# Expert attention of the first pair moved forward in a two-layer cross-attention and expert kernel

## The chip, the cores and the metric

The kernel runs on the 8 NeuronCores of one Trainium2 chip. Each core has its own 4 of the 32 batches and all weights; the cores don't exchange anything. The metric is the device time in microseconds of the slowest core. Each core has a matrix engine (TensorE, PE in the rows), a vector engine (VectorE, DVE), an activation engine (ScalarE, ACT), a general engine (GpSimd, POOL) and a queue of transfers (SyncE, SP). Each engine works through its own instruction list in order and waits on semaphores.

## The reference

```python
# x: (32, 128, 128), ctx_768: (32, 77, 96), all float32
x = x + _L0_xattn_ref(_layernorm(x), ctx_768, ...)   # 16 heads of 64, keys and values from ctx_768
x = x + _L0_ffn_ref(_layernorm(x), ...)              # router: top 4 of 16 experts, plus a shared one
x = x + _L1_xattn_ref(_layernorm(x), ctx_768, ...)   # as the first, other weights
x = x + _L1_ffn_ref(_layernorm(x), ...)

def _L1_ffn_ref(x, ...):                             # the part that the change moves
    q, k, v = x @ Wq + bq, x @ Wk + bk, x @ Wv + bv
    attn = softmax(einsum('bqh,bkh->bqk', q, k) / sqrt(H))
    x = x + einsum('bqk,bkh->bqh', attn, v) @ Wo + bo
    gates = softmax(x @ Wg + bg)                     # 8 experts, all of them used
    hmid = relu(einsum('bsh,ehd->bsed', x, W1) + b1)
    eout = einsum('bsed,edh->bseh', hmid, W2) + b2
    return x + einsum('bse,bseh->bsh', gates, eout)
```

## The kernel before

Matmuls in full precision are done as three products of rounded parts (`split3`: high by high, high by low, low by high), so each operand has a high part, which ACT rounds while it copies, and a low part, which DVE or POOL subtracts. The transposes and the smaller matmuls take float32 as it is.

A core's 4 batches form two pairs. Cross-attention goes by items: an item is one batch with 8 of the 16 heads, 8 items (0 to 7) per layer, the first pair's items 0 to 3, then the second pair's. `slot(L, k, ...)` stands in each engine's program and interleaves three stages: slot k does the scores and the softmax of item k, the normalisation of item k - 1 on POOL, and for item k - 2 the transposes of its weights (`weights_T`), the product with the values (`attended`) and the copy of that (oT). When all four heads' groups of a batch are there, `projected(L, b, halves)` multiplies oT with Wo in two halves of 4 matmuls, and DVE adds the result to x (`updated(L, b)`). `fill` is what is put between for the next stage. The layer-1 code is `x1_fill` on PE and DVE, `x1_before` and `x1_after` on ACT.

Behind the last slot, k = 8, stands `f1_start`, which holds the rest of the cross-attention of the last items mixed with the experts' own attention of the first pair (pair 0: `f1_tokens_T(0)`, `f1_qk(0)`, `f1_v(0)`, `f1_scores(0)`, `f1_weights_T(0)`, `f1_attended(0)`, `f1_hidden_T(0)`). Then `f1` runs the experts: 32 steps, each an up-projection `f1_up(s)` and a down-projection `f1_down(s)`. The first 16 work on one pair at a time, and the experts' attention of the second pair is laid between them. On ACT `w_hi(n)` rounds the n-th piece of the expert weights, and POOL's `w_lo` (later DVE's) makes its low part. `keep_f1_clock(6)` is six matmuls whose result nobody reads.

What sets the order is the code itself: each engine's program lists its steps by hand. The PSUM memory has 8 banks that are shared out by tables (`BANK1`, `WO_BANK`); a bank is freed by a wait on the step that read it last. On lines: PE's `projected` is L590 of the profile, `attended` L560, `weights_T` L540, `f1_tokens_T` L870, `f1_v` L894, `f1_scores` L902, `f1_weights_T` L908, `f1_attended` L915, `f1_hidden_T` L921, `keep_f1_clock` L1006 and all `split3` matmuls L80 to L82. On ACT the exponentials of an item are L1125, its two pT copies L1131, an oT copy L1136, `w_hi` L1097, `f1_exps` L1313, a relu L1342 and its rounding `f1_hi` L1349. On DVE `updated` is L1501, `f1_maxima` L1730 and `f1_hidden_lo` L1749.

Of the kernel before, what the change touches and what calls it, by code (L numbers as in the profile page):

```python
# [95 lines left out]
def attended_on_act(L, j):  # L96

    return L == 1 and j != ITEMS - 2

# [70 lines left out]
def network(nc, a, out):  # L170
    with ExitStack() as ctx:
# [165 lines left out]
        WO_SLOTS = {5: (0,), 6: (1,), 9: (2, 3)}  # L337

        def pair_ps(b):

            return ps[:, b * BANK:(b + 2) * BANK].rearrange("p (h c) -> p h c", h=2)[:, :, 0:KW].rearrange("p h (b k) -> p h b k", b=NB)
# [76 lines left out]
        def _(pe):  # L418
# [145 lines left out]
            def projected(L, b, halves=(0, 1)):  # L564

                S = X[L]
                if halves == (1,):

                    pe.wait_ge(S["oT_sb"], second_half(b) + 1)
                    projected_half(L, b, 1)  # L570
                    return
                if b == 0:
                    pe.wait_ge(LD["wo0"] if L == 0 else LD["wo1"], 32)

                pe.wait_ge(S["oT_sb"], second_half(b) + 1 if 1 in halves or WO_BANK[b] == 6 else second_half(b) - 1)

                if b == 1:
                    pe.wait_ge(S["x_upd"], b)
                elif b % PAIR == 1:
                    pass  # L580
                elif L == 0:
                    pe.wait_ge(*((S["v_sb"], 8), (F["gate_sb"], 1))[b // PAIR])
                else:
                    pe.wait_ge(M["t_sb"], 3)
                for half in halves:
                    projected_half(L, b, half)

            def projected_half(L, b, half):
                for c in range(HALF * half, HALF * (half + 1)):
                    last = T.matmul(bank(WO_BANK[b], P, P), oT[:, c, b % PAIR], wo[L][:, c * P:(c + 1) * P], start=c == 0, stop=c == NCH - 1)  # L590
                if half == 1:
                    last.then_inc(X[L]["wo_psum"], 1)

            def slot(L, k, fill):


                if 2 <= k < ITEMS + 2:
                    weights_T(L, k - 2)
                if k < ITEMS:
                    scores(L, k)  # L600
                fill(k, True)
                if k == ITEMS + 1:

                    projected(L, 2, (0,))
                if 2 <= k < ITEMS + 2:
                    attended(L, k - 2)
                for b in WO_SLOTS.get(k, ()):
                    projected(L, b, (1,) if b == 2 else (0, 1))
                fill(k, False)
# [217 lines left out]
            def x1_fill(k, ahead):  # L827
# [12 lines left out]
                if ahead:  # L840
                    if k == 8:
                        f1_tokens_T(0)
                        projected(1, 2, (0,))
                    return
                if k == 4:
# [3 lines left out]
                if k == 3:  # L849
# [5 lines left out]
                    T.transpose(bank(7, P, P, 2 * P), bv1[:], ident[:]).then_inc(M["t_psum"], 1)  # L855
                if k == 8:
                    f1_qk(0)
                    f1_v(0)

# [13 lines left out]
            def f1_qk(pr):  # L873
# [3 lines left out]
                if pr == 0:  # L877
                    pe.wait_ge(M["qk_hi"], 1)
                    pe.wait_ge(M["by_pool"], 1)

                    pe.wait_ge(X[1]["sub"], ITEMS)
                else:

                    pe.wait_ge(X[1]["x_upd"], NB)
                ts = slice(pr * PW, (pr + 1) * PW)
                split3(T, bank(BANK1["q"][pr], P, PW), qk_h[:, 0:P], qk_l[:, 0:P], xh[:, ts], xl[:, ts])
                split3(T, bank(BANK1["k"][pr], P, PW, PW), qk_h[:, P:], qk_l[:, P:], xh[:, ts], xl[:, ts]).then_inc(M["qk_psum"], 1)

# [102 lines left out]
            def f1_start():  # L991

                weights_T(1, ITEMS - 1)
                f1_scores(0)
                attended(1, ITEMS - 1)
                projected(1, 2, (1,))
                f1_weights_T(0)
                projected(1, 3, (0,))
                f1_attended(0)
                projected(1, 3, (1,))  # L1000
                f1_hidden_T(0)
                keep_f1_clock(6)

# [4 lines left out]
            def f1():  # L1008

                f1_up(0)  # L1010
                f1_logits(0)
                f1_up(1)
                f1_tokens_T(1)
                f1_up(2)
                f1_qk(1)
                f1_down(0)
                f1_v(1)
# [72 lines left out]
        def _(act):  # L1090
# [47 lines left out]
            def slot(L, k, before_exp, after_exp):  # L1138
# [3 lines left out]
                if (L, k) == (1, 1):  # L1142
                    weights_T(1, 0)
                if 2 <= k < ITEMS + 2 and attended_on_act(L, k - 2):
                    attended(L, k - 2)
                if k < ITEMS:
                    exps(L, k)
# [113 lines left out]
            def x1_before(k):  # L1261
# [14 lines left out]
                if k < ITEMS - 1:  # L1276
                    w_hi(k)

            def x1_after(k):
                if k == 0:  # L1280
                    keys(1, 7, KEYS1_BANK[7])
                    values(1, 6, values_bank(1, 6))
                    values(1, 7, values_bank(1, 7))
                if k == 8:
                    f1_tokens(0)
                    w_hi(7)
                    f1_tokens_sb(0)
                    f1_queries(0)

# [60 lines left out]

            def f1_start():
                weights_T(1, ITEMS - 1)
                w_hi(8)
                f1_exps(0)
                attended(1, ITEMS - 1)
                w_hi(9)
                f1_weights_T(0)
                f1_hidden(0)
                f1_hidden_sb(0)

            def f1():
                f1_relu(0)
                f1_tokens(1)
                f1_hi(0)
                f1_relu(1)
                f1_tokens_sb(1)
                f1_gate_exps(0)
                f1_relu(2)
                f1_queries(1)
                f1_hi(2)  # L1370
# [66 lines left out]
        def _(dve):  # L1437
# [60 lines left out]
            def updated(L, b):  # L1498
                dve.wait_ge(X[L]["wo_psum"], b + 1)
                dve.wait_ge(X[L]["bo_added"], b // PAIR + 1)  # L1500
                V.tensor_tensor(xb(b), xb(b), bank(WO_BANK[b], P, P), ALU.add).then_inc(X[L]["x_upd"], 1)  # L1501

            def slot(L, k, fill):
# [8 lines left out]
                if (L, k) == (1, 1):  # L1512
                    keys_lo(1, 7, KEYS1_BANK[7])
                if k < ITEMS and (L, k) != (0, 1):
                    maxima(L, k)
# [267 lines left out]
            def x1_fill(k, ahead):  # L1783
                if ahead:
                    if k == 0:
                        keys_lo(1, 6, KEYS1_BANK[6])
                    if k == 7:
                        normalise(3, 0)
                    if k == 8:
                        f1_tokens_lo(0)  # L1790
                    return
# [4 lines left out]
                if k == 6:  # L1796
                    moments(3, 0, (X[1]["x_upd"], PAIR))
                if k == 8:
                    f1_keys()
                    f1_values(0)  # L1800

            def f1_start():
                f1_maxima(0)
                f1_softmax(0)
                updated(1, 2)
                f1_hidden(0)
# [3 lines left out]
            def f1():  # L1810
                f1_hidden_lo(0)
                normalise(3, 1)
                f1_gate_maxima(0)
                f1_tokens_lo(1)
                f1_lo(0)
                f1_lo(1)
# [224 lines left out]
```

## Time and profile before

| | us |
|---|---|
| median of 3 runs | 206.25 (205.62 to 206.29) |
| the profiled execution | 205.14 |
| its span on the slowest core, first to last instruction | 203.4 |
| spans of the other cores | 201.7 to 203.1 |
| PE busy | 191.6 |
| DVE busy | 155.2 |
| ACT busy | 130.3 |
| POOL busy | 72.8 |

The span is what one core needs from its first to its last instruction; the time of the execution has a little around it. An engine's busy time is the sum of its instructions' times. A matmul's end is modelled, and consecutive matmuls overlap in the rows, so for PE the starts tell more than the durations.

### The profile page before, as it was taken

How to read it: one execution, taken by the hardware profiler on the slowest of the kernel's cores; microseconds unless marked ns; L12 is line 12 of the kernel's file. 1: busy time of each engine (PE TensorE's matmuls, PEld its weight loads, DVE VectorE, ACT ScalarE, POOL GpSimd, SP SyncE). 2: the span in 40 equal slices, each digit the busy share in tenths (PEclk: the TensorE clock that was granted, in tenths of full speed). 3: DMA queues.
4: the chain of work that ended last, by engine and by line, in shares of the span. 5: the costliest groups of instructions: out<-in, count | busy, mean ns of one | idle time of the engine just before them, and what ended most of it. 6: DMA issues, size and time to landing. Idle time of an engine off the chain costs nothing.

```text
span 203.4 us, 3871 instructions; the slowest of 8 cores (201.7 to 203.4 us)
## 1 busy us (share of the span) xinstructions
PE 191.6 (94%) x1376; PEld 157.3 (77%) x1376; DVE 155.2 (76%) x329; ACT 130.3 (64%) x252; POOL 72.8 (36%) x93
## 2 busy tenths in 40 slices
PE   7788989999999998999998999999999999999994
PEld 2477867789989895666875889888998979887773
DVE  0277978787784899886789786774587888999984
ACT  2266947565570679683667886566399789866630
POOL 0012545255240103643406968585200006432220
PEclk9999999999999999999999999999999999999999
DMA  5999741000033000000042203303403008100001
GB/s 85 244 255 210 187 141 49 2 0 5 0 103 106 0 3 0 0 0 2 16 92 83 91 24 94 101 7 103 106 0 104 5 4 231 79 0 2 0 0 52
DMA packets 16565, 13.15 MB, mean 65 GB/s; under 512 B 3625, under 2 KB 14451, under 8 KB 16419
## 3 DMA queue, kind: packets, MB, share of 16 engines
q1 hardware_dynamic: 16547, 12.91, 24.4%
q8 instruction: 11, 0.18, 0.4%
q14 instruction: 7, 0.06, 0.1%
HBM read 12.63 MB, written 0.28 MB: 63 GB/s over the span
## 4 chain that ended last, share of the span: by engine, by line
PE 68%; DVE 15%; ACT 7%; DMA 3%; issue 3%; POOL 2%; SPq 1%; DVEq 0%
PE banks L80 13%; PE banks L81 11%; PE banks L82 11%; PE banks L590 7%; PE banks L560 7%; PE banks L540 6%; DMA ctx_raw<-in_ctx 3%; DVE kp_l L1536 2%; PE banks L484 2%; DVE x_prob L1483 2%; PE banks L651 1%; DVE x_mx L1476 1%; ACT x_pT L1131 1%; DVE f_w_l L1702 1%; PE banks L471 1%
## 5 line engine op out<-in xcount | busy, mean ns | idle before, releaser
L1921 POOL TENSOR_TENSOR x_prob<-x_prob,x_ri 128x308 f32<-128x308 f32 x32 | 21.7, 699 | 26.4 <-DVE x_ri L1491 26.3
L1342 ACT ACTIVATE f_h<-banks,f_cols 128x256 f32<-128x256 f32 (+1 forms) x48 | 24.5, 547 | 6.7 <-PE banks L82 5.9
L1781 DVE TENSOR_TENSOR f_hl<-f_h,f_hh 128x512 fp32r<-128x512 f32 x32 | 22.8, 722 | 3.1 <-ACT f_hh L1349 1.7
L2003 POOL TENSOR_TENSOR f_acc<-f_acc,f_part 128x256 f32<-128x256 f32 (+1 forms) x10 | 11.4, 1141 | 35.2 <-ACT f_acc L1395 19.4
L1131 ACT COPY x_pT<-banks 77x512 f32<-77x512 f32 x32 | 17.1, 582 | 8.0 <-PE banks L540 7.8
L80 PE MATMUL banks<-f_hh,f_w_h 128*128 128x256 f32 (+1 forms) x58 | 20.7, 356 | 1.1 <-POOL f_hl L1952 0.5
L80 PE MATMUL banks<-xh,f_w_h 128*128 128x256 f32 (+1 forms) x58 | 20.4, 352 | 0.6 <-ACT f_h L1208 0.4
L81 PE MATMUL banks<-xl,f_w_h 128*128 128x256 f32 (+1 forms) x58 | 19.3, 334 | 0.0
L81 PE MATMUL banks<-f_hl,f_w_h 128*128 128x256 f32 (+1 forms) x58 | 19.3, 332 | 0.0
L82 PE MATMUL banks<-f_hh,f_w_l 128*128 128x256 f32 (+1 forms) x58 | 19.2, 331 | 0.0
L82 PE MATMUL banks<-xh,f_w_l 128*128 128x256 f32 (+1 forms) x58 | 19.2, 331 | 0.0
L540 PE MATMUL banks<-ident,x_prob 128*77 128x128 f32 x128 | 17.5, 276 | 1.6 <-POOL x_prob L1921 1.4
L560 PE MATMUL banks<-x_pT,v 77*64 77x128 f32 x256 | 17.5, 279 | 0.5 <-ACT x_pT L1131 0.5
L540 PEld LDWEIGHTS banks<-ident,x_prob 128*77 128x77 f32 x128 | 14.5, 147 | 4.1 <-POOL x_prob L1921 3.6
L560 PEld LDWEIGHTS banks<-x_pT,v 77*64 77x64 f32 x256 | 13.6, 136 | 4.1 <-issue 2.1
L590 PE MATMUL banks<-wo,x_oT 128*128 128x128 f32 x128 | 16.5, 280 | 0.0
L1476 DVE TENSOR_REDUCE x_mx<-banks 128x8 f32<-128x616 f32 x16 | 12.5, 784 | 4.5 <-PE banks L82 4.5
L590 PEld LDWEIGHTS banks<-wo,x_oT 128*128 128x128 f32 x128 | 15.1, 192 | 1.0 <-issue 1.0
L80 PEld LDWEIGHTS banks<-f_hh,f_w_h 128*128 128x128 f32 x58 | 10.9, 188 | 6.3 <-issue 2.0
L1489 DVE TENSOR_REDUCE x_rs<-x_prob 128x8 f32<-128x616 f32 x16 | 12.5, 783 | 2.8 <-ACT x_prob L1125 2.7
L1125 ACT ACTIVATE x_prob<-x_prob 128x616 f32<-128x616 f32 x16 | 11.5, 718 | 4.6 <-DVE x_prob L1483 4.5
L1116 ACT CAST kp_h<-banks 128x616 fp32r<-128x616 f32 x16 | 10.8, 677 | 5.0 <-PE banks L82 4.9
(234 smaller groups left out, 491.7 us busy)
## 6 DMA issues: line engine op xcount, KB each, us to landing
raw<-in_L_ffn_W SPq DMA_DIRECT2D x8, 512.0 KB, 4.4
wo<-in_L_xattn_Wo SPq DMA_DIRECT2D x2, 512.0 KB, 7.8
f_gb<-gates_by_expert SPq DMA_DIRECT2D x2, 512.0 KB, 5.6
f_gb<-gates_by_expert SPq DMA_DIRECT2D x1, 1024.0 KB, 8.7
raw<-in_L_xattn_Wv SPq DMA_DIRECT2D x2, 384.0 KB, 6.4
raw<-in_L_xattn_Wq SPq DMA_DIRECT2D x2, 256.0 KB, 5.9
f_h<-in_L_ffn_up_w SPq DMA_DIRECT2D x1, 512.0 KB, 8.5
f_h<-in_L_ffn_down_w SPq DMA_DIRECT2D x1, 512.0 KB, 5.8
```

The costliest lines, as they stand in the source:

```text
L80: pe.matmul(out, a_hi, b_hi, start=first, stop=False)
L81: pe.matmul(out, a_hi, b_lo, start=False, stop=False)
L82: return pe.matmul(out, a_lo, b_hi, start=False, stop=last)
L540: last = T.transpose(bank(4 + odd, NK, P, m * P), prob[:, j % 3, HALF * odd + m], ident[:])
L560: last = T.matmul(ps[DH * odd:DH * (odd + 1), at:at + P], v[:, b, h * DH:(h + 1) * DH], pT[:, j % 2, HALF * odd + m], start=True, stop=True)
L590: last = T.matmul(bank(WO_BANK[b], P, P), oT[:, c, b % PAIR], wo[L][:, c * P:(c + 1) * P], start=c == 0, stop=c == NCH - 1)
L1131: S_.copy(pT[:, j % 2, HALF * odd:HALF * (odd + 1)].rearrange("k m t -> k (m t)"), bank(4 + odd, NK, BANK)).then_inc(X[L]["t_sb"], 1)
L1342: last = S_.activation(h1[:, s % RING1, hs], bank(s % 2, P, hs.stop - hs.start, hs.start), ACT.Relu, bias=cols[:, c:c + 1])
L1476: x_steps[L].link(V.tensor_reduce(mx[:, j % 2].rearrange("p (o m) -> p o m", o=2), sim_ps(j), AX_X, ALU.max))
L1489: x_steps[L].link(V.tensor_reduce(rs[:, j % 2], prob[:, j % 3], AX_X, ALU.add))
L1781: V.tensor_tensor(hl1[:, b], h1[:, b], hh1[:, b].bitcast(F32), ALU.subtract).then_inc(M["h_lo"], 1)
L1921: G.tensor_tensor(prob[:, j % 3, hs], prob[:, j % 3, hs], ri[:, j % 2, hs].unsqueeze(2).broadcast_to([P, HALF, NK]), ALU.mult).then_inc(X[ ...
```

## The change

No work is added or taken away but five of the six `keep_f1_clock` matmuls and the engine of one copy; steps are put in another order, on three engines.

- Slot 6: `projected(1, 1)` goes ahead of `attended(1, 4)` on PE, and the exponentials of item 6 go ahead of the oT copy of item 4 on ACT.
- Slots 7 and 8: `normalise(3, 0)` goes ahead of item 7's maxima on DVE, `f1_tokens_T(0)` to the end of slot 7, its cast ahead of the oT copy of item 5 on ACT; `f1_qk(0)`, `f1_scores(0)` and the softmax of the pair come ahead of the transposes of item 7; `f1_v(0)` goes behind these.
- The oT copy of item 6 goes from DVE to ACT.
- `f1_start`: `attended(1, 7)` and `f1_attended(0)` stand ahead of `projected(1, 3)`, whose halves lie on either side of `f1_hidden_T(0)`. Its PSUM bank is 4 instead of 6, so that its first half no longer waits for the oT copy of item 7.
- `f1`: `f1_tokens_T(1)` moves behind `f1_up(2)`, `f1_qk(1)` behind `f1_down(0)`, with the matching steps on ACT and DVE.

```diff
 def attended_on_act(L, j):
-    return L == 1 and j != ITEMS - 2
+    return L == 1
...
+        def wo_ps(L, b):
+            return bank(4, P, P) if (L, b) == (1, 3) else bank(WO_BANK[b], P, P)
...
-                pe.wait_ge(S["oT_sb"], second_half(b) + 1 if 1 in halves or WO_BANK[b] == 6 else second_half(b) - 1)
+                pe.wait_ge(S["oT_sb"], second_half(b) + 1 if 1 in halves or (L, WO_BANK[b]) == (0, 6) else second_half(b) - 1)
...
@@ PE, slot @@
+                if (L, k) == (1, 6):
+                    projected(1, 1)
                 if 2 <= k < ITEMS + 2:
                     attended(L, k - 2)
...
@@ PE, x1_fill @@
                     if k == 8:
-                        f1_tokens_T(0)
+                        f1_qk(0)
                         projected(1, 2, (0,))
+                        f1_scores(0)
...
-                if k == 8:
-                    f1_qk(0)
-                    f1_v(0)
+                if k == 7:
+                    f1_tokens_T(0)
...
@@ PE, f1_start @@
                 weights_T(1, ITEMS - 1)
-                f1_scores(0)
-                attended(1, ITEMS - 1)
+                f1_v(0)
                 projected(1, 2, (1,))
                 f1_weights_T(0)
+                attended(1, ITEMS - 1)
+                f1_attended(0)
                 projected(1, 3, (0,))
-                f1_attended(0)
+                f1_hidden_T(0)
                 projected(1, 3, (1,))
-                f1_hidden_T(0)
-                keep_f1_clock(6)
+                keep_f1_clock(1)
...
@@ PE, f1 @@
                 f1_up(1)
+                f1_up(2)
                 f1_tokens_T(1)
-                f1_up(2)
+                f1_down(0)
                 f1_qk(1)
-                f1_down(0)
...
@@ ACT, x1_before, x1_after @@
+                if k == 7:
+                    f1_tokens(0)
+                if k == 8:
+                    f1_tokens_sb(0)
+                    f1_queries(0)
+                    f1_exps(0)
...
-                if k == 8:
-                    f1_tokens(0)
-                    w_hi(7)
-                    f1_tokens_sb(0)
-                    f1_queries(0)
...
@@ ACT, f1_start @@
+                w_hi(7)
                 weights_T(1, ITEMS - 1)
                 w_hi(8)
-                f1_exps(0)
                 attended(1, ITEMS - 1)
+                f1_weights_T(0)
                 w_hi(9)
-                f1_weights_T(0)
                 f1_hidden(0)
...
@@ ACT, f1 @@
                 f1_relu(0)
-                f1_tokens(1)
                 f1_hi(0)
                 f1_relu(1)
-                f1_tokens_sb(1)
                 f1_gate_exps(0)
                 f1_relu(2)
+                f1_tokens(1)
+                f1_tokens_sb(1)
...
@@ DVE, slot, x1_fill, f1_start, f1 @@
+                if (L, k) == (1, 7):
+                    normalise(3, 0)
...
                     if k == 7:
-                        normalise(3, 0)
+                        f1_tokens_lo(0)
                     if k == 8:
-                        f1_tokens_lo(0)
+                        f1_keys()
+                        f1_maxima(0)
...
-                f1_maxima(0)
                 f1_softmax(0)
+                f1_values(0)
                 updated(1, 2)
...
                 f1_hidden_lo(0)
+                f1_gate_maxima(0)
                 normalise(3, 1)
-                f1_gate_maxima(0)
+                f1_lo(0)
                 f1_tokens_lo(1)
-                f1_lo(0)
```

PE from the transposes of item 7 to the first up-projection, before (ident and x_prob are `weights_T`, x_pT and v `attended`, wo and x_oT `projected`; f_vo is `f1_v`, f_kT and f_qT `f1_scores`, f_att `f1_weights_T`, f_attT `f1_attended`, xn `f1_hidden_T`):

```order
L540 MATMUL banks<-ident,x_prob 77x128 x8
L902 MATMUL banks<-f_kT,f_qT 128x128 x2
L560 MATMUL banks<-x_pT,v 64x128 x8
L590 MATMUL banks<-wo,x_oT 128x128 x4
L908 MATMUL banks<-ident,f_att 128x128 x2
L590 MATMUL banks<-wo,x_oT 128x128 x4
L915 MATMUL banks<-f_v,f_attT 128x128 x2
L590 MATMUL banks<-wo,x_oT 128x128 x4
L921 MATMUL banks<-ident,xn 128x128 x2
L1006 MATMUL banks<-f_w_h 128x512 x6
```

And the same stretch of PE now:

```order
L544 MATMUL banks<-ident,x_prob 77x128 x8
L905 MATMUL banks<-f_vo,xT 128x128 x2
L597 MATMUL banks<-wo,x_oT 128x128 x4
L919 MATMUL banks<-ident,f_att 128x128 x2
L564 MATMUL banks<-x_pT,v 64x128 x8
L926 MATMUL banks<-f_v,f_attT 128x128 x2
L597 MATMUL banks<-wo,x_oT 128x128 x4
L932 MATMUL banks<-ident,xn 128x128 x2
L597 MATMUL banks<-wo,x_oT 128x128 x4
L1017 MATMUL banks<-f_w_h 128x512
```

The product of item 7 moved behind the transposes of the expert attention's weights, directly ahead of `f1_attended(0)`, and the projection's last half moved behind `f1_hidden_T(0)`.

ACT in slot 8 and `f1_start`, before, from the pT copies of item 6 to the copy of the expert attention's weights (f_w_h is `w_hi`, f_qT the queries, f_att the exponentials, f_attT the copy of the weights):

```order
L1131 COPY x_pT<-banks 77x512 x2
L1293 CAST xh<-banks 128x256
L1097 CAST f_w_h<-raw 128x512
L1298 COPY xT<-banks 128x256
L1304 ACTIVATE f_qT<-banks,f_cols 128x256
L1131 COPY x_pT<-banks 77x512 x2
L1097 CAST f_w_h<-raw 128x512
L1313 ACTIVATE f_att<-f_att 128x256
L1136 COPY x_oT<-banks 128x4x128
L1097 CAST f_w_h<-raw 128x512
L1317 COPY f_attT<-banks 128x256
```

And ACT now, from behind the cast of the tokens, in slot 7, to the same copy:

```order
L1147 COPY x_oT<-banks 128x4x128
L1136 ACTIVATE x_prob<-x_prob 128x616
L1142 COPY x_pT<-banks 77x512 x2
L1312 COPY xT<-banks 128x256
L1318 ACTIVATE f_qT<-banks,f_cols 128x256
L1327 ACTIVATE f_att<-f_att 128x256
L1147 COPY x_oT<-banks 128x4x128
L1108 CAST f_w_h<-raw 128x512
L1142 COPY x_pT<-banks 77x512 x2
L1108 CAST f_w_h<-raw 128x512
L1147 COPY x_oT<-banks 128x4x128
L1331 COPY f_attT<-banks 128x256
```

The exponentials of the expert attention, the oT copy of item 6 and a rounding of weights now stand ahead of the second pT copies, those of item 7.

ACT at the start of the experts, before (f_h is a relu, f_hh its rounding, xh and xT the second pair's tokens, f_gates the gate's exponentials):

```order
L1342 ACTIVATE f_h<-banks,f_cols 128x256 x2
L1293 CAST xh<-banks 128x256
L1349 CAST f_hh<-f_h 128x512
L1342 ACTIVATE f_h<-banks,f_cols 128x256 x2
L1298 COPY xT<-banks 128x256
L1332 ACTIVATE f_gates<-f_gates 128x16
L1342 ACTIVATE f_h<-banks,f_cols 128x256 x2
L1304 ACTIVATE f_qT<-banks,f_cols 128x256
```

And the same place on ACT now:

```order
L1356 ACTIVATE f_h<-banks,f_cols 128x256 x2
L1363 CAST f_hh<-f_h 128x512
L1356 ACTIVATE f_h<-banks,f_cols 128x256 x2
L1346 ACTIVATE f_gates<-f_gates 128x16
L1356 ACTIVATE f_h<-banks,f_cols 128x256 x2
L1307 CAST xh<-banks 128x256
L1312 COPY xT<-banks 128x256
L1318 ACTIVATE f_qT<-banks,f_cols 128x256
```

The cast of the second pair's tokens moved from behind the first relu to behind the third.

## Rows read from the trace of the kernel before

**Rows 1.** The page's first part: busy time, share and instructions of each engine.

```profile
PE 191.6 (94%) x1376; PEld 157.3 (77%) x1376; DVE 155.2 (76%) x329; ACT 130.3 (64%) x252; POOL 72.8 (36%) x93
```

**Rows 2.** Timeline, PE: start, duration, line, operation, shapes, count, idle before.

```profile
130.47 1.09 PE L560 MATMUL banks<-x_pT,v 77*64 77x128 f32 x16
...
136.47 1.04 PE L540 MATMUL banks<-ident,x_prob 128*77 128x128 f32 x8
137.34 0.61 PE L902 MATMUL banks<-f_kT,f_qT 128*128 128x128 f32 x4
138.22 1.09 PE L560 MATMUL banks<-x_pT,v 77*64 77x128 f32 x16 [0.27 <-ACT x_pT L1131]
...
141.66 0.61 PE L915 MATMUL banks<-f_v,f_attT 128*128 128x128 f32 x4
142.10 1.06 PE L590 MATMUL banks<-wo,x_oT 128*128 128x128 f32 x8
143.00 0.38 PE L921 MATMUL banks<-ident,xn 128*128 128x128 f32 x2
143.13 1.65 PE L1006 MATMUL banks<-f_w_h 128*128 128x512 f32 x6
144.69 0.36 PE L80 MATMUL banks<-xh,f_w_h 128*128 128x256 f32 x1
```

**Rows 3.** Timeline, ACT, slot 8 to the experts.

```profile
132.39 0.72 ACT L1125 ACTIVATE x_prob<-x_prob 128x616 f32<-128x616 f32 x1 [0.19 <-DVE x_prob L1483]
133.01 1.05 ACT L1131 COPY x_pT<-banks 77x512 f32<-77x512 f32 x2
...
134.22 0.63 ACT L1097 CAST f_w_h<-raw 128x512 fp32r<-128x512 f32 x1
...
138.91 0.42 ACT L1313 ACTIVATE f_att<-f_att 128x256 f32<-128x256 f32 x1 [0.22 <-DVE f_att L1731]
139.36 0.59 ACT L1136 COPY x_oT<-banks 128x512 f32<-128x512 f32 x1
...
143.41 0.37 ACT L1322 CAST xh<-banks 128x256 fp32r<-128x256 f32 x1 [2.08 <-PE banks L921]
```

**Rows 4.** Timeline, DVE, slot 6 to the experts.

```profile
128.85 0.29 DVE L1501 TENSOR_TENSOR x<-x,banks 128x128 f32<-128x128 f32 x1 [1.37 <-PE banks L590]
...
137.99 0.42 DVE L1730 TENSOR_REDUCE f_smax<-banks 128x2 f32<-128x256 f32 x1 [0.90 <-PE banks L902]
...
143.20 0.29 DVE L1501 TENSOR_TENSOR x<-x,banks 128x128 f32<-128x128 f32 x1 [0.47 <-PE banks L590]
...
144.20 0.39 DVE L1749 TENSOR_TENSOR xl<-banks,xh 128x256 fp32r<-128x256 f32 x1
```

**Rows 5.** Timeline, PE, in the experts: f1_qk(1) and f1_v(1).

```profile
148.00 0.36 PE L80 MATMUL banks<-xh,f_qk_h 128*128 128x256 f32 x1 [0.25 <-issue]
...
149.55 0.61 PE L894 MATMUL banks<-f_vo,xT 128*128 128x128 f32 x4
```

**Rows 6.** Timeline, ACT, the first steps of the experts.

```profile
145.68 0.84 ACT L1342 ACTIVATE f_h<-banks,f_cols 128x256 f32<-128x256 f32 x2 [0.68 <-PE banks L82]
...
147.34 0.62 ACT L1349 CAST f_hh<-f_h 128x512 fp32r<-128x512 f32 x1
147.86 0.84 ACT L1342 ACTIVATE f_h<-banks,f_cols 128x256 f32<-128x256 f32 x2
148.58 0.38 ACT L1298 COPY xT<-banks 128x256 f32<-128x256 f32 x1
...
148.95 0.85 ACT L1342 ACTIVATE f_h<-banks,f_cols 128x256 f32<-128x256 f32 x2
```

**Rows 7.** Timeline, PE, the start of the kernel: matmuls of 512 columns.

```profile
1.46 3.59 PE L425 MATMUL banks<-xT 128*128 128x512 bf16 x8 [1.46 <-DVE xT L1862]
...
5.40 1.03 PE L425 MATMUL banks<-xT 128*128 128x512 bf16 x4
```

**Rows 8.** Busy time by stretch: us of PE, PEld, DVE, ACT, POOL; granted clock; DMA.

```profile
200.00:204.00 4.00, 0.65 (x4) 0.45 (x4) 0.73 (x2) 0.00 (x0) 0.00 (x0) 0.91 0.22 66
```

More of the change, by code:

```diff
@@ L588, in projected_half, with projected_part @@
             def projected_half(L, b, half):
-                for c in range(HALF * half, HALF * (half + 1)):
-                    last = T.matmul(bank(WO_BANK[b], P, P), oT[:, c, b % PAIR], wo[L][:, c * P:(c + 1) * P], start=c == 0, stop=c == NCH - 1)
-                if half == 1:
+                projected_part(L, b, HALF * half, HALF * (half + 1))
+            def projected_part(L, b, c0, c1):
+                for c in range(c0, c1):
+                    last = T.matmul(wo_ps(L, b), oT[:, c, b % PAIR], wo[L][:, c * P:(c + 1) * P], start=c == 0, stop=c == NCH - 1)
+                if c1 == NCH:
                     last.then_inc(X[L]["wo_psum"], 1)
@@ L607, in slot @@
                 for b in WO_SLOTS.get(k, ()):
-                    projected(L, b, (1,) if b == 2 else (0, 1))
+                    if (L, k) != (1, 6):
+                        projected(L, b, (1,) if b == 2 else (0, 1))
                 fill(k, False)
@@ L879, in f1_qk @@
                     pe.wait_ge(M["by_pool"], 1)
-                    pe.wait_ge(X[1]["sub"], ITEMS)
+                    pe.wait_ge(X[1]["sub"], ITEMS - 1)
                 else:
@@ L886, in f1_qk @@
                 split3(T, bank(BANK1["q"][pr], P, PW), qk_h[:, 0:P], qk_l[:, 0:P], xh[:, ts], xl[:, ts])
+                if pr == 0:
+                    pe.wait_ge(X[1]["sub"], ITEMS)
                 split3(T, bank(BANK1["k"][pr], P, PW, PW), qk_h[:, P:], qk_l[:, P:], xh[:, ts], xl[:, ts]).then_inc(M["qk_psum"], 1)
@@ L1143, in slot @@
                     weights_T(1, 0)
+                if (L, k) == (1, 6):
+                    exps(L, k)
                 if 2 <= k < ITEMS + 2 and attended_on_act(L, k - 2):
                     attended(L, k - 2)
-                if k < ITEMS:
+                if k < ITEMS and (L, k) != (1, 6):
                     exps(L, k)
@@ L1500, in updated @@
                 dve.wait_ge(X[L]["bo_added"], b // PAIR + 1)
-                V.tensor_tensor(xb(b), xb(b), bank(WO_BANK[b], P, P), ALU.add).then_inc(X[L]["x_upd"], 1)
+                V.tensor_tensor(xb(b), xb(b), wo_ps(L, b), ALU.add).then_inc(X[L]["x_upd"], 1)
             def slot(L, k, fill):
@@ L1797, in x1_fill @@
                     moments(3, 0, (X[1]["x_upd"], PAIR))
-                if k == 8:
-                    f1_keys()
-                    f1_values(0)
             def f1_start():
-                f1_maxima(0)
                 f1_softmax(0)
+                f1_values(0)
                 updated(1, 2)
```

## The prediction

> **What bounds the kernel now.** I read the page first: TensorE (PE) is busy for 191.6 of 203.4 us [rows 1]. Then I read the timelines of the four engines from 124 us on, where the change begins, and looked for PE rows that do not follow each other and for the row that releases the late one. From 144.69 us, where the first up-projection of the experts starts [rows 2], PE is almost gapless until its last matmuls. So the end of the kernel follows from two numbers: when f1_up(0) starts, and how much PE stands in the first steps behind it. Everything further back keeps its order and is paced by PE; I take it as shifted, not changed.
>
> What holds f1_up(0) now: the second half of projected(1, 3) starts at 142.10, and f1_up(0) 2.59 later, at 144.69 [rows 2]. Between them DVE does updated(1, 3) at 143.20, two pairs of statistics behind it, and only then the low part of the tokens, at 144.20, though the cast that this needs ran at 143.41 [rows 3, 4]. The six matmuls of keep_f1_clock (143.13, 1.65 us) fill PE during that wait [rows 2]; they compute nothing that is used.
>
> **The change, step by step.** All times are on the clock of the profiled execution. An engine's next row starts about 0.1 before the end of the last one: 132.39 + 0.72 is 133.11, the next starts at 133.01 [rows 3]; a release to another engine takes about 0.05.
>
> *Slots 6 and 7.* projected(1, 1) goes ahead of attended(1, 4), a PE stretch of about 1.0 us. Its update on DVE, which waits for PE at 128.85 [rows 4], comes that much earlier, and with it the statistics, POOL's power and the normalised tokens, which DVE now writes ahead of the last maxima. So f1_tokens_T(0) can run right behind attended(1, 5), which starts at 130.47 and takes 1.0 [rows 2]: at 131.5. The tokens are then not late for anything; what is late next is ScalarE (ACT).
>
> *ACT, slots 7 and 8.* The cast of the tokens follows the transposes by 0.41 (143.00 to 143.41 [rows 2, 3]): 131.9. In the new order ACT then does, one behind the other, the cast (0.3), the oT copy of item 5 (0.5, from 0.59 less the overlap), exps(7) (0.6, 132.39 to 133.01), the two pT copies of item 6 (0.95, from 1.05), xT (0.3) and the queries (0.5) [rows 3]. That is 3.15 us: the queries are ready at 135.0. On PE this leaves two pauses, 0.25 in front of f1_qk(0) (DVE's low part, about 0.4 behind a cast and 0.4 long) and 0.5 in front of f1_scores(0).
>
> *Scores to weights.* f1_scores(0) at 135.0; the maxima 0.65 later (137.34 to 137.99), the exponentials 0.92 after those (137.99 to 138.91) [rows 2 to 4]: 136.6. PE has meanwhile done attended(1, 6) and comes to the transposes of item 7 at 136.5, as it did before (136.47 [rows 2]).
>
> *Item 7.* Here I see the loss. In front of the pT copies of item 7, ACT now has f1_exps(0) (136.6, 0.3), the oT copy of item 6 (0.5), which DVE did before, and w_hi(7) (0.6, the row at 134.22, where it filled a pause [rows 3]). The copies start at 138.0 and end at 139.05, so attended(1, 7) starts at 139.1, against 138.22 [rows 2]. Its oT copy follows 1.14 later (138.22 to 139.36 [rows 2, 3]), at 140.25; and the copy of the expert attention's weights, for which the transposes were finished about 139.1, stands behind that in ACT's queue: 140.75 to 141.1. PE finishes attended(1, 7) at 140.15 and has f1_attended(0) next, which needs that copy: **PE stands for 1.0 us**, to 141.15.
>
> *To the first up-projection.* From 141.15: f1_attended(0) 0.44 (141.66 to 142.10), projected(1, 3)'s first half 0.9 (142.10 to 143.00), f1_hidden_T(0) 0.15 (143.00 to 143.13 [rows 2]), then the second half at 142.65, against 142.10. The 2.59 us from there to f1_up(0) stay, since DVE's order (update, statistics, low part) is the same: 145.25 against 144.69, **+0.55**. The cast of the hidden tokens is now early (about 142.9), but DVE reaches it no sooner. Five keep_f1_clock matmuls less are worth nothing, as PE waits there anyhow.
>
> *Inside the experts.* Before, f1_tokens_T(1) stood behind f1_up(1), its cast on ACT ahead of everything that is slow, and f1_qk(1) started at 148.00, 3.31 after f1_up(0), following a pause of 0.25; f1_v(1) started at 149.55, 4.86 after it [rows 2, 5]. Now ACT does relu(0) (0.99 after f1_up(0): 144.69 to 145.68), 0.72 each for a relu (147.86 to 148.58), hi(0) 0.52 (147.34 to 147.86), relu(1) 0.72, the gate's exponentials 0.1 (a copy of the tokens and they take 0.37 together, 148.58 to 148.95) and relu(2) 0.72, and only then the cast [rows 2, 6]: 0.99 + 0.72 + 0.52 + 0.72 + 0.1 + 0.72 = 3.77 after f1_up(0). DVE's low part ends 0.8 later, so f1_qk(1) starts at 4.65; it takes 0.78 (it and f1_down(0) take 1.55 together, 148.00 to 149.55), and f1_v(1) starts at 5.43 instead of 4.86. f1_down(0), which now goes ahead of it, covers 0.77 from about 3.15, so PE stands near 0.3 before it and 0.7 behind it, where it stood 0.4 in all: **+0.57**. The next steps (f1_scores(1), the gates) take their data from this one and follow.
>
> *Edits at nothing.* The last projection in bank 4 takes the wait for the oT copy of item 7 off its first half, which in the new order starts after that copy anyway; if it did not, it would cost the 0.5 of one copy. DVE loses an oT copy of 0.7 us at a place where it waits. Earlier normalise(3, 0) stands ahead of maxima(7) but ends with the scores of item 7. POOL's low part of piece 7 comes some 3 us later, since w_hi(7) does (134.22, 137.4); behind it stands the bias of the hidden tokens, needed only at 141.8, and on SP's queue the load of weight unit 6, which nobody reads until the second half of the experts; if that cover went, it would cost PE up to those 3.
>
> **Sum.** +0.55 + 0.57 = +1.1 us. The profiled execution took 205.14 for a span of 203.4; it becomes 206.25. It lies 1.1 below the median of the runs shown, 206.25, so I add the difference to the median: **207.3**.
>
> **Rivals.**
> (a) *Only one of the two losses stands* (+0.55), because PE's pauses in the experts are made up further back, or because ACT is less backed up in slot 8 than I add. For it: a pause inside the experts needs to be made up only where PE still waits for something that is not paced by PE. Against: DVE and ACT there wait for PE. 206.8, within 0.3%, which is about what a measurement of this kernel can tell from no change.
> (b) *It is faster*: the point is how early PE comes to the transposes of item 7. If ACT were not backed up in slot 8, the two pauses of 0.25 and 0.5 in front of it would go, and f1_up(0) would start 0.75 sooner than summed, at 144.5, 0.2 ahead of now; if the cast of the second tokens also found ACT free, PE would lose neither the 0.57 nor the 0.4 it stands there now. Together 0.6 faster: 205.65. It decides from about 0.75 us less work on ACT between 131.9 and 135.0. For it: the exponentials of the first pair come 2.3 us earlier than now (136.6, 138.91), and the normalised tokens are early. Against it: ACT's order is fixed, and the pause of 1.0 in front of f1_attended(0) does not depend on any of this, since the copy that it waits for stands behind the oT copy of item 7 (1.14 + 0.5 + 0.4 after attended(1, 7) starts, which itself takes 1.0).
> (c) *The clock falls.* Where six matmuls kept PE busy there is one, and by my times PE stands 1.0 and then 1.4 us out of five. At the start of the kernel eight matmuls of 512 columns take 3.59, the next four 1.03 [rows 7]: half speed costs 3.59 - 8 x 0.26 = 1.5 us before it is regained. Together with the sum +2.6: 208.9. Against it: the one stretch with a lower granted clock in this trace is the last, 0.91 over 4 us in which PE worked for 0.65 [rows 8]; the pauses here are less than half of that.
> The Trainium skill ("TensorE: Matmul & The Clock Gate", Part 1) holds that half speed is TensorE's resting state and that pausing brings it back, which speaks against cutting these matmuls; by that rule the time would be that of (c), and the trace's last row agrees with it in kind.
> (d) *The reordering changes nothing that is measured*: the slower front is absorbed whole, 206.3. For it there is only the pause pattern of other cores, which I cannot see from one.
>
> **How the numbers follow.** Forecast 0.52, (a) 0.18, (b) 0.11, (c) 0.08, (d) 0.11. Slower by over 0.3% is the forecast, (c) and a little of (a): 0.63. Faster is (b): 0.11. Within 0.3% is the rest: 0.26. The range reaches from (b), 205.6, to a pause of 1.0 us more than summed, 208.2; outside lie (c) and the half of (b) that would come out lower still.
>
> **What would show it.** Right: f1_attended(0) released by ACT's copy of the weights with about 1 us of PE idle before it; attended(1, 7) near 2.6 us after the start of the transposes of item 7 instead of 1.75; f1_up(0) about 2.6 after the second half of projected(1, 3); f1_qk(1) about 4.65 after f1_up(0), released by DVE. Wrong: PE gapless between item 7's transposes and f1_hidden_T(0), or f1_v(1) less than 5 us after f1_up(0). A granted clock under 1.00 between 140 and 150 us would be (c).

## The result, and the profile after

The changed kernel takes 207.2 us (median of 13 runs, 206.46 to 209.29), the kernel before 205.62 (median of 13 runs, the 3 shown at first and 10 taken beside it). The ratio is 1.0095 with an interval of [1.007, 1.012]: slower by 0.7 to 1.2%, that is by 1.4 to 2.5 us. The ratio leaves out one slow run of before (219.61 us) and is not the quotient of the two medians above. The prediction said 207.3 on a median of 206.25, so about +1.1 us: right in sign and in the time, but the close agreement in the time is in part luck, a median of before that was 0.6 too high; the loss itself is larger than the one predicted.

The page's first part, busy time, share and instructions, of the slowest core after (against [rows 1]):

```profile
PE 191.2 (92%) x1371; PEld 156.8 (76%) x1371; DVE 155.0 (75%) x328; ACT 130.9 (63%) x253; POOL 72.7 (35%) x93
```

PE does the same work less five `keep_f1_clock` matmuls, so what was lost is time in which PE stands idle. The spans and granted clocks of two cores after:

```profile
core 3: 207.5 us, clock 0.992
...
core 5: 205.3 us, clock 1.000
```

Core 3 was late at the kernel's start in this one execution, before anything that the change touches (it begins the scores of item 6 at 127.38, core 5 at 125.25), so I read core 5, the core of the rows before. The comparison starts where the steps are still the same: at the scores of item 6, the first `kp_h` matmul behind the projection of slot 5, at 124.71 before and 125.25 after. **A row of after less 0.54 is on the clock of before.** From that point on, all 8 cores of a kernel agree within 0.1 us on each stretch, so one profile tells steps of 0.1 us apart, which the times cannot.

Timeline, PE, after, from slot 7 to the experts (start, duration, line, operation, shapes, count, idle before and its releaser; the answers to [rows 2]):

```profile
131.98 0.44 PE L880 MATMUL banks<-ident,xn 128*128 128x128 f32 x2
...
133.68 0.36 PE L80 MATMUL banks<-xh,f_qk_h 128*128 128x256 f32 x1 [0.39 <-issue]
...
135.65 0.71 PE L913 MATMUL banks<-f_kT,f_qT 128*128 128x128 f32 x4
...
137.32 1.10 PE L544 MATMUL banks<-ident,x_prob 128*77 128x128 f32 x8
138.25 0.61 PE L905 MATMUL banks<-f_vo,xT 128*128 128x128 f32 x4
138.70 1.06 PE L597 MATMUL banks<-wo,x_oT 128*128 128x128 f32 x8
139.59 0.38 PE L919 MATMUL banks<-ident,f_att 128*128 128x128 f32 x2
139.90 1.09 PE L564 MATMUL banks<-x_pT,v 77*64 77x128 f32 x16
141.96 0.71 PE L926 MATMUL banks<-f_v,f_attT 128*128 128x128 f32 x4 [0.96 <-ACT f_attT L1331]
142.51 1.06 PE L597 MATMUL banks<-wo,x_oT 128*128 128x128 f32 x8
143.40 0.38 PE L932 MATMUL banks<-ident,xn 128*128 128x128 f32 x2
143.62 1.06 PE L597 MATMUL banks<-wo,x_oT 128*128 128x128 f32 x8
144.43 0.48 PE L1017 MATMUL banks<-f_w_h 128*128 128x512 f32 x1
146.21 0.36 PE L80 MATMUL banks<-xh,f_w_h 128*128 128x256 f32 x1 [1.30 <-issue]
```

Two pauses stand out where [rows 2] has none: 0.96 ahead of f1_attended(0), released by ACT, and 1.30 ahead of f1_up(0). f1_up(0) starts 20.96 after the scores of item 6, before 19.98: +0.98. What ACT and DVE do in these pauses (timelines, after; against [rows 3] and [rows 4]):

```profile
138.62 1.06 ACT L1142 COPY x_pT<-banks 77x512 f32<-77x512 f32 x2
139.58 0.63 ACT L1108 CAST f_w_h<-raw 128x512 fp32r<-128x512 f32 x1
141.04 0.59 ACT L1147 COPY x_oT<-banks 128x512 f32<-128x512 f32 x1 [0.84 <-PE banks L564]
141.53 0.38 ACT L1331 COPY f_attT<-banks 128x256 f32<-128x256 f32 x1
...
143.82 0.37 ACT L1336 CAST xh<-banks 128x256 fp32r<-128x256 f32 x1 [1.40 <-PE banks L932]
```

```profile
144.71 0.29 DVE L1515 TENSOR_TENSOR x<-x,banks 128x128 f32<-128x128 f32 x1 [1.58 <-PE banks L597]
145.03 0.49 DVE L1462 BATCH_NORM_STATS2 bn<-x 128x6 f32<-128x128 f32 x2
145.56 0.25 DVE L1465 BATCH_NORM_AGGREGATE mv<-bn 128x2 f32<-128x6 f32 x2
145.72 0.39 DVE L1765 TENSOR_TENSOR xl<-banks,xh 128x256 fp32r<-128x256 f32 x1
```

ACT stands idle for 0.84 before the oT copy of item 7, with the copy of the weights behind it, whose data (PE L919, 139.59) is long there. DVE has the cast of the hidden tokens from 144.19 on (143.82 + 0.37), but first waits for PE, updates, and takes the statistics.

Timelines, PE and then ACT, after, at the start of the experts (against [rows 5] and [rows 6]):

```profile
149.47 0.39 PE L80 MATMUL banks<-f_hh,f_w_h 128*128 128x256 f32 x1 [0.18 <-DVE f_hl L1797]
...
151.09 0.36 PE L80 MATMUL banks<-xh,f_qk_h 128*128 128x256 f32 x1 [0.63 <-ACT xh L1307]
...
151.87 0.61 PE L905 MATMUL banks<-f_vo,xT 128*128 128x128 f32 x4
```

```profile
147.20 0.84 ACT L1356 ACTIVATE f_h<-banks,f_cols 128x256 f32<-128x256 f32 x2 [0.68 <-PE banks L82]
148.07 0.62 ACT L1363 CAST f_hh<-f_h 128x512 fp32r<-128x512 f32 x1
148.60 0.83 ACT L1356 ACTIVATE f_h<-banks,f_cols 128x256 f32<-128x256 f32 x2
149.32 0.21 ACT L1346 ACTIVATE f_gates<-f_gates 128x16 f32<-128x16 f32 x1
149.43 0.84 ACT L1356 ACTIVATE f_h<-banks,f_cols 128x256 f32<-128x256 f32 x2
150.14 0.39 ACT L1307 CAST xh<-banks 128x256 fp32r<-128x256 f32 x1
```

The cast of the second tokens starts 3.93 after f1_up(0) and f1_v(1) 5.66, before 4.86.

### The profile page after: what moved, and what is told of

Same layout as the page of the kernel before. It is cut to its first block, busy times and chain, and to the rows that moved or that the text cites. A ratio compares the mean times of both kernels' runs of the same rounds, so it can differ in the third digit from the quotient of the medians.

```text
span 207.5 us, 3861 instructions; the slowest of 8 cores (203.1 to 207.5 us)
## 1 busy us (share of the span) xinstructions
PE 191.2 (92%) x1371; PEld 156.8 (76%) x1371; DVE 155.0 (75%) x328; ACT 130.9 (63%) x253; POOL 72.7 (35%) x93
## 4 chain that ended last, share of the span: by engine, by line
PE 68%; DVE 12%; ACT 10%; DMA 4%; issue 3%; POOL 1%; SPq 1%; ACTq 0%; DVEq 0%
PE banks L80 13%; PE banks L81 11%; PE banks L82 11%; PE banks L564 8%; PE banks L597 7%; PE banks L544 6%; DMA ctx_raw<-in_ctx 4%; ACT f_h L1356 2%; DVE kp_l L1552 2%; PE banks L488 2%; ACT x_pT L1142 2%; DVE x_prob L1497 2%; PE banks L661 1%; DVE x_mx L1490 1%; PE banks L475 1%
```

## The experiments

The table has the same stretches for every kernel, read from each profile as above (us): from the scores of item 6 to f1_up(0), from f1_up(0) to f1_v(1), from f1_up(0) to the transposes of the gate weights of the first pair (`f1_gates_T(0)`, behind f1_v(1) in either order), from those to the start of PE's last group of matmuls, and the whole (the first, third and fourth of these together). "By steps" is 1 plus the difference of the whole to that of before, divided by 205.6; "by times" is the measured ratio to before, with its interval.

| kernel | to f1_up(0) | to f1_v(1) | to f1_gates_T(0) | to the last | whole | by steps | by times |
|---|---|---|---|---|---|---|---|
| before | 19.98 | 4.86 | 6.47 | 47.97 | 74.43 | 1 | 1 |
| after | 20.96 | 5.66 | 7.30 | 47.58 | 75.85 | 1.0069 | 1.0095 [1.007, 1.012] |
| e1_front_only | 20.97 | 4.86 | 6.47 | 47.58 | 75.02 | 1.0029 | 1.0032 [0.9996, 1.0067] |
| e2_experts_only | 19.99 | 5.66 | 7.30 | 47.97 | 75.26 | 1.0040 | 1.0049 [1.0018, 1.008] |
| e3_weights_copy_first | 19.94 | 5.67 | 7.31 | 47.60 | 74.85 | 1.0020 | 1.0025 [0.9992, 1.0058] |
| e4_low_part_first | 19.51 | 5.66 | 7.30 | 47.61 | 74.42 | 1.0000 | 0.9985 [0.9955, 1.0014] |
| e7_w7_behind | 20.97 | 5.66 | 7.30 | 47.60 | 75.88 | 1.0071 | 1.0068 [1.0044, 1.0091] |
| e10_ot6_on_dve | 21.37 | 5.66 | 7.30 | 47.97 | 76.63 | 1.0107 | 1.0118 [1.0054, 1.0183] |
| e12_tokens_ahead | 20.97 | 4.93 | 6.57 | 47.59 | 75.13 | 1.0034 | 1.0026 [0.9999, 1.0053] |
| e13_one_more_dve | 20.97 | 5.67 | 7.31 | 47.96 | 76.25 | 1.0089 | one run |
| e14_pool_waits | 20.89 | 5.66 | 7.30 | 47.60 | 75.80 | 1.0067 | one run |
| e11_three_moves | 18.48 | 5.00 | 6.65 | 47.59 | 72.70 | 0.9916 | 0.9929 [0.9904, 0.9953] |

The ratio by steps lies in the interval of the times for all of them but after itself, where the steps give 1.0069 and the interval begins at 1.007; e7, whose steps are those of after, gave 1.0068. I take +1.42 us as the change's own loss: +0.98 up to f1_up(0), +0.83 in the first experts, -0.39 behind them.

**The two halves apart.** e1 puts the experts' order of before back into after (on PE and DVE as on ACT, shown here); e2 makes that reordering alone, in before.

```diff
                 f1_relu(0)
+                f1_tokens(1)
                 f1_hi(0)
                 f1_relu(1)
+                f1_tokens_sb(1)
                 f1_gate_exps(0)
                 f1_relu(2)
-                f1_tokens(1)
-                f1_tokens_sb(1)
                 f1_queries(1)
```

> The changed kernel with the first steps of the experts (the order of f1 on PE, ACT and DVE) put back as before; the moved front stays. Two losses that add up: f1_up(0) stays about 1.0 us later than in the kernel before, f1_v(1) comes 4.86 after f1_up(0) again instead of 5.66, so the time is about 1.0 us above before (ratio 1.005), some 0.8 below the changed kernel. Rival, all of the loss lies in the front and the experts' pauses are made up further back: no difference from the changed kernel, ratio 1.0095. Rival, the clock: the time stays at the changed kernel's and a granted clock under 1.00 shows at 145 to 150 us.

> The kernel before with only the first steps of the experts in the new order (f1 on PE, ACT and DVE). Two losses that add up: f1_up(0) as before, f1_v(1) 5.6 to 5.7 after it instead of 4.86, the time about 0.8 us above before (ratio 1.004). Rival, the new order of the experts costs only behind the late front (its second tokens come late there): no difference from before, ratio 1.000.

Measured 1.0032 and 1.0049. The interval of e1 reaches just below 1, so it is the steps that tell the halves apart: in e1 f1_up(0) is as late as after and the experts are as before; in e2 the reverse. The two losses are independent and add up (0.59 and 0.83 of the whole make the 1.42 of after), which rival (a) denied. What neither expectation had: e1's last stretch is 47.58, not 47.97.

**Which queue holds f1_attended(0).** e3 moves one line on ACT, the copy of the weights ahead of the oT copy of item 7:

```diff
                 w_hi(8)
-                attended(1, ITEMS - 1)
                 f1_weights_T(0)
+                attended(1, ITEMS - 1)
                 w_hi(9)
```

> The changed kernel with one ACT step moved: the copy of the expert attention's weights goes ahead of the oT copy of item 7 instead of behind it. If PE's pause in front of f1_attended(0) is on the path: it goes (0.96 in the trace), the second half of projected(1, 3) and f1_up(0) come about 0.95 sooner, and the time is about 0.95 us below the changed kernel (ratio to before 1.005). Rival, something else holds f1_up(0) (the statistics or ACT): f1_up(0) stays and the time is that of the changed kernel, 1.0095.

f1_up(0) came 1.02 sooner (19.94 for 20.96): the whole pause of 0.96 was this place in the queue. e7 takes the rounding `w_hi(7)` from ahead of the pT copies of item 7, which the prediction counted among what makes attended(1, 7) late:

```diff
             def f1_start():
-                w_hi(7)
                 weights_T(1, ITEMS - 1)
+                w_hi(7)
                 w_hi(8)
```

> The changed kernel with w_hi(7) behind the pT copies of item 7 on ACT instead of ahead of them. If PE is not waiting for these copies (in the trace it starts attended(1, 7) 0.04 behind its own transposes): the copies come 0.5 sooner, f1_attended(0) and f1_up(0) do not move by more than 0.1, ratio 1.009. Rival, the rounding of weights in front of the copies is the loss of the front: f1_up(0) about 0.5 us sooner, ratio 1.007.

Nothing moved. Timelines, ACT and then PE, of e7:

```profile
136.23 1.06 ACT L1142 COPY x_pT<-banks 77x512 f32<-77x512 f32 x2
```

```profile
137.72 0.38 PE L919 MATMUL banks<-ident,f_att 128*128 128x128 f32 x2
138.03 1.09 PE L564 MATMUL banks<-x_pT,v 77*64 77x128 f32 x16
140.08 0.71 PE L926 MATMUL banks<-f_v,f_attT 128*128 128x128 f32 x4 [0.96 <-ACT f_attT L1331]
```

The copies end at 137.29 and attended(1, 7) starts at 138.03, right behind the step ahead of it on PE. So attended(1, 7) is where it is because the new order puts three PE steps between the transposes of item 7 and it, not because ACT is backed up.

**Who makes the low part late.** e4 moves the low part of the hidden tokens, on DVE, ahead of updated(1, 3):

```diff
                 f1_hidden(0)
+                f1_hidden_lo(0)
                 updated(1, 3)
 ...
             def f1():
-                f1_hidden_lo(0)
                 f1_gate_maxima(0)
```

> The changed kernel with one DVE step moved: the low part of the hidden tokens (f1_hidden_lo(0)) goes ahead of updated(1, 3) and the statistics. If DVE's order holds f1_up(0): PE's wait in front of f1_up(0) (1.3 in the trace) goes, f1_up(0) starts about 0.3 behind the end of projected(1, 3), and the time is 1.2 to 1.4 us below the changed kernel (ratio to before 1.003 to 1.004). Rival, the second pair's tokens, which are no sooner, take it back in the experts: f1_up(0) sooner by 1.3 but f1_v(1) later after it by as much, no gain, 1.0095.

f1_up(0) 1.45 sooner (19.51), 0.9985 [0.9955, 1.0014] against before. This delay was in before too, under the six `keep_f1_clock` matmuls; the change left it and took its filling away.

**The experts.** e12 changes one line on ACT, the cast of the second tokens ahead of the third relu:

```diff
                 f1_gate_exps(0)
-                f1_relu(2)
                 f1_tokens(1)
+                f1_relu(2)
```

> The changed kernel with one ACT step moved: the cast of the second pair's tokens goes ahead of relu(2) instead of behind it; all orders on PE and DVE stay. If ACT's backlog is what makes f1_qk(1) late: the cast starts 0.7 sooner, f1_qk(1) runs right behind f1_down(0), f1_v(1) about 4.9 after f1_up(0) instead of 5.66, the time 0.7 to 0.8 us below the changed kernel (ratio to before 1.0055 to 1.006). Rival, the exchange of f1_qk(1) and f1_down(0) on PE itself costs it: f1_v(1) stays near 5.6, ratio 1.0095.

f1_v(1) came at 4.93 instead of 5.66: one relu's place is worth 0.73 of the 0.80.

**The oT copy of item 6.** e10 gives it back to DVE:

```diff
-    return L == 1
+    return L == 1 and j != ITEMS - 2
```

> The changed kernel with the oT copy of item 6 on DVE again. The copy then stands in front of the sums of the first pair's softmax on DVE, and ACT has 0.5 less in front of item 7's pT copies: f1_up(0) within 0.2 of the changed kernel. From the transposes of the first gates to the last matmul PE took 47.97 us on every core in the kernel before and 47.58 with the moved front. If that 0.4 hangs on how many instructions DVE has had by then (one less without this copy), it comes back here: 47.95, ratio 1.011. Rival, it hangs on something else of the front: 47.58, ratio 1.0095.

f1_up(0) came 0.41 later than after, not within 0.2. Timelines of e10, PE (the transposes of the first pair's weights), POOL and DVE:

```profile
139.02 0.44 PE L919 MATMUL banks<-ident,f_att 128*128 128x128 f32 x2 [0.18 <-DVE f_att L1754]
...
137.41 1.28 POOL L1928 TENSOR_TENSOR f_w_l<-raw,f_w_h 128x512 fp32r<-128x512 f32 x1 [1.82 <-ACT f_w_h L1108]
...
137.77 1.19 DVE L1754 TENSOR_TENSOR f_att<-f_att,f_sinv 128x256 f32<-128x256 f32 x1
```

In the new order DVE does the first pair's softmax at that place, and PE now waits for its last step, the multiplication f_att. The copy ahead of it makes that step start only 0.27 later than after (13.44 for 13.17 behind the scores of item 6). But it takes 1.19 where it took 0.42 after, beside a low part on POOL that starts 0.48 sooner, since ACT, without the copy, rounds piece 7 sooner. With 0.42 it would have ended before PE came to the transposes (14.34 after), so by these rows the long multiplication, and not the copy's own time, is what PE waits for; this was read and not tried. In this order the copy was better on ACT, by 0.78 of the whole.

**The gain behind the experts' start.** In e1, as in after, the last stretch was 0.39 shorter than in before. It sits at one row, the low part of the hidden activations of step 6. Timelines, ACT and DVE, of before, of e1, and of e13, which is after with one memset more in DVE's list, 23 us ahead of this row, whose data nobody uses at that time:

```profile
158.89 0.62 ACT L1349 CAST f_hh<-f_h 128x512 fp32r<-128x512 f32 x1
...
159.96 0.69 DVE L1781 TENSOR_TENSOR f_hl<-f_h,f_hh 128x512 fp32r<-128x512 f32 x1 [0.78 <-PE banks L82]
```

```profile
159.80 0.62 ACT L1363 CAST f_hh<-f_h 128x512 fp32r<-128x512 f32 x1
...
160.53 0.69 DVE L1797 TENSOR_TENSOR f_hl<-f_h,f_hh 128x512 fp32r<-128x512 f32 x1 [0.43 <-ACT f_hh L1363]
```

```profile
160.78 0.62 ACT L1363 CAST f_hh<-f_h 128x512 fp32r<-128x512 f32 x1
...
161.85 0.69 DVE L1797 TENSOR_TENSOR f_hl<-f_h,f_hh 128x512 fp32r<-128x512 f32 x1 [0.78 <-PE banks L82]
```

```diff
                 f1_values(0)
+                V.memset(gsum[:, 0:1], 0.0)
                 updated(1, 2)
```

> The changed kernel with one more, idle DVE instruction (it zeroes one column that a later step overwrites), put in front of updated(1, 2), where DVE waits for PE. It has nothing to do with the steps that follow. If the 0.4 us inside the experts hangs on the place of an instruction in DVE's list: gates to last matmul 47.95 again, as in the kernel before, f1_up(0) unchanged at 20.96 after the scores of item 6, and f1_lo(6) about 0.4 late. Rival, it hangs on where the oT copy of item 6 is done: 47.58.

The subtraction starts 0.11 after the cast's end in e1 (159.80 + 0.62 = 160.42), but 0.45 after it in before and in e13. All kernels with 329 rows on DVE (before, e2, e10, e13) have 47.96 or 47.97, all with 328 have 47.58 to 47.61. So the 0.39 hangs on how many instructions stand ahead in DVE's list, not on the order of the steps (e13 is one run, but its 8 cores agree): the change got it because DVE lost one instruction, the oT copy. What the engine does there is not shown.

**The long normalisation.** After, normalise(3, 0) takes 1.37 and not the 0.59 of before. e14 lets POOL wait for it before its own normalisation of item 6:

```diff
-                normed(1, k - 1)
                 if k == 7:
                     pool.wait_ge(LN["xn"], 3 * NB + PAIR)
+                normed(1, k - 1)
```

> The changed kernel with POOL waiting for the normalised tokens before it normalises item 6's weights, not behind that. If normalise(3, 0) takes 1.37 instead of 0.59 because POOL works beside it: it takes 0.6, item 7's maxima start 0.5 sooner, f1_qk(0) 0.2 to 0.3 sooner, while POOL's weights come 0.7 later, just in time for the transposes; f1_up(0) moves by less than 0.2. Rival, the 1.37 comes from waiting for the second statistic: it stays near 1.3.

Timelines of after (POOL, DVE) and then of e14 (DVE, POOL, PE):

```profile
130.27 1.36 POOL L1935 TENSOR_TENSOR x_prob<-x_prob,x_ri 128x308 f32<-128x308 f32 x2
...
130.34 1.37 DVE L1470 TENSOR_SCALAR xn<-x,mv,rstd 128x128 f32<-128x128 f32 x2 [0.17 <-POOL rstd L1914]
```

```profile
129.92 0.60 DVE L1470 TENSOR_SCALAR xn<-x,mv,rstd 128x128 f32<-128x128 f32 x2 [0.17 <-POOL rstd L1914]
...
130.60 1.36 POOL L1935 TENSOR_TENSOR x_prob<-x_prob,x_ri 128x308 f32<-128x308 f32 x2 [0.72 <-DVE xn L1470]
...
135.16 0.71 PE L913 MATMUL banks<-f_kT,f_qT 128*128 128x128 f32 x4 [0.35 <-ACT f_qT L1318]
```

Alone it takes 0.60, so the long time came from POOL's work beside it. But f1_up(0) gained only 0.07: PE's pause ahead of f1_qk(0) went, and one ahead of f1_scores(0) came, since ACT's queries are no earlier. That ACT bounds slot 8 was right.

**The three moves together.** e11 is after with the edits of e3, e4 and e12.

> The changed kernel with all three moves: the copy of the weights ahead of the oT copy of item 7, the low part of the hidden tokens ahead of the last update, the cast of the second tokens ahead of relu(2). If the three waits are separate links of one chain: f1_up(0) 1.0 + 1.45 us sooner than in the changed kernel, f1_v(1) about 4.9 after it, and as the front then ends about 1.5 us sooner than in the kernel before, the time is 1.5 to 1.9 us below before (ratio 0.991 to 0.993). Rival, the statistics of the last update, which come no sooner than the projection, become the bound: f1_tokens_T(1) waits 0.5 to 1.0 us for the normalised tokens and the ratio is 0.995 to 0.998.

It takes 204.0 us against 205.44, 0.9929 [0.9904, 0.9953]: faster than either kernel. Timeline, PE:

```profile
138.92 1.09 PE L564 MATMUL banks<-x_pT,v 77*64 77x128 f32 x16
139.94 0.71 PE L926 MATMUL banks<-f_v,f_attT 128*128 128x128 f32 x4
...
142.41 0.48 PE L1017 MATMUL banks<-f_w_h 128*128 128x512 f32 x1
142.73 0.36 PE L80 MATMUL banks<-xh,f_w_h 128*128 128x256 f32 x1
```

Both pauses of after are gone, and f1_up(0) follows at 18.48: 2.48 less than after, which is 1.02 from e3 and 1.45 from e4, added. The change's idea, the first pair's attention forward between the items, does free PE; it lost because three steps on ACT and DVE stood in queues behind slower ones.

## Why the prediction was right or wrong

- *f1_up(0) later by 0.55*: mechanism right, size off; it was 0.98. The pause ahead of f1_attended(0) is 0.96 where 1.0 was said, with the releaser that was said, and the 2.59 from the second half of projected(1, 3) is there to the hundredth (143.62 to 146.21). f1_attended(0) was due at 141.15 and came at 141.42, and the transposes of item 7 were as late already (136.78 for 136.5): f1_scores(0) starts at 135.11 for 135.0, and from there to these transposes PE needs 1.67 (135.65 to 137.32) where the prediction has 1.5. f1_attended(0) then took 0.55 to the next step instead of 0.44, and f1_hidden_T(0) 0.22 instead of 0.15. Terms taken from rows in one surrounding were some 0.1 to 0.2 longer in the other.
- *Item 7, "The copies start at 138.0 … so attended(1,7) starts at 139.1"*: the times are right (138.08 and 139.36, 2.58 behind the transposes), the cause is not. By e7 the copies could be half a microsecond earlier for nothing; PE's own order sets it.
- *f1_v(1) later by 0.57*: mechanism right, size off; it was 0.80, and 0.83 at the gates. The term "0.72" for the first relu was taken from a row in which another step follows; hi(0) reads what the relu writes and starts 0.87 behind it (147.20 to 148.07), and the whole chain to the cast took 3.93, not 3.77. From the cast to f1_qk(1) it was 0.95 (150.14 to 151.09) for 0.88. PE waited 0.63 ahead of f1_qk(1), as said near 0.7, and 0.18 for 0.3 ahead of f1_down(0). The row of that wait names ACT's cast, where DVE had been forecast; but the cast ends at 150.53, and the low part on DVE at 150.98, 0.11 ahead of f1_qk(1):

```profile
150.56 0.42 DVE L1728 TENSOR_TENSOR xl<-banks,xh 128x256 fp32r<-128x256 f32 x1 [1.14 <-ACT xh L1307]
```

- *"Everything further back … shifted, not changed"*: failed by -0.39 (e1, e13). It goes the other way from the two terms above, so the sum, +1.1 for +1.42, misses by less than they do.
- *"Earlier normalise(3, 0) … ends with the scores of item 7"*: failed; it took 1.37, and f1_qk(0) came at 133.14 where the prediction's terms give about 132.75 (131.9 + 0.4 + 0.4, and the release). e14: worth 0.07.
- *The other edits at nothing*: the bank does play no part after, since the oT copy of item 7 ends at 141.63 and the first half of projected(1, 3) starts at 142.51; it was not tried alone. The bias of the hidden tokens on POOL was covered: it ends at 140.75, and DVE, which adds to it, waits for PE until 142.71. The oT copy of item 6 was not at nothing (e10: 0.78).
- *Rivals (a), (b) and (d)*: e1 and e2 rule out (a) and (d), as each half alone loses, by steps, what it loses in after. (b) did not come about; of the three moves that make the kernel faster in e11 it named one, the cast of the second tokens.
- *Rival (c)*, the clock. Busy time by stretch, first after and then before (us of PE, PEld, DVE, ACT, POOL; granted clock; DMA):

```profile
140.00:150.00 10.00, 7.56 (x67) 6.80 (x68) 3.56 (x14) 5.09 (x14) 4.81 (x7) 1.00 0.37 107
...
0.00:5.00 5.00, 3.54 (x9) 1.42 (x10) 0.48 (x1) 1.28 (x1) 0.34 (x6) 1.00 0.53 80
```

The granted clock stays at 1.00, the 2.4 GHz level, through pauses of 0.96 and 1.30 within 5.3 us. This reading alone is not enough, as it is 1.00 in the first 5 us too, where eight matmuls take 3.59 [rows 7]. But in e1, which has the same two pauses, PE's steps right behind them take the 6.47 of before, so no matmul ran slower there. The Trainium skill ("TensorE: Matmul & The Clock Gate", Part 1), which the prediction set beside this rival, holds half speed to be TensorE's resting state; it did not come back in these pauses. The five matmuls that went were filling and nothing more.

## What to carry to other kernels

When a step is moved forward, ask for each engine that serves it what stands ahead of its copy or its low part in that engine's queue; one step that waits for late data there gives back all that the move freed. Matmuls that only fill time hide a wait: before cutting them, look for whom PE waits underneath, since that wait is the one to move. And anchor two profiles at the last step that they share: differences of 0.1 us are then plain, while the intervals from ten or twelve runs here reach about 0.5 us or more to either side. A step on DVE can also become longer by what POOL does beside it.

## What was not expected of the hardware

- Two normalisations on DVE take 0.60 us alone and 1.37 beside two POOL operations, which take 1.36 either way: each lasts as long as its POOL neighbour. In e10 a multiplication takes 1.19 beside POOL's low part and 0.42 without it. The Trainium skill ("SBUF — State Buffer", "SBUF: two separate sides") says that GpSimd shares a port pair with those VectorE operations that run in a two-port mode or read two inputs from SBUF, and that whichever starts first has the pair for its whole instruction while the other stands. The traces agree in that POOL started first both times (130.27 and 130.34; 137.41 and 137.77) and DVE got longer; that the port is the cause was not tried.
- One DVE instruction fewer took 0.39 us off a stretch over 20 us further on, and one idle memset put it back. The Trainium skill ("Runtime: NRT & Kernel Launch", "Instruction fetch mechanics") says that instructions come in blocks of 256 and that passing from one to the next is mostly hidden; that this is what was seen is possible and was not tried.
- f1_attended(0), four matmuls of 128 columns, took 0.55 to the next step behind attended(1, 7), with a wait ahead of it (after) or without (e11, 139.94 to 140.49), and 0.44 behind a projection (before, 141.66 to 142.10). The reason was not tried.
